# An eight-layer transformer on one core: shared PSUM bank respaced, moduli in fives, late stages begun in the stage in front

### Which function is being tuned?

```python
x = x + attn_a(ln(x))     # 16 heads of 8, causal
x = x + ffn(ln(x))        # sqrt((x @ cos(th))**2 + (x @ sin(ph))**2), the "moduli"
x = x + attn_b(ln(x))     # 16 heads of 8, RoPE on x, not causal
x = x + ffn(ln(x))
x = x + block(ln(x))      # causal linear attention, 16 heads of 64, then ln, gelu MLP 128-512-128
x = x + fp4_mlp(ln(x))    # FP4 quantise x and weights in blocks of 16; silu(gate) * up; quantise; down
x = x + attn_c(ln(x))     # one head, softmax over the queries
x = x + fp4_mlp(ln(x))
```

### What does the change do?

In STREAM, the projection of k, its splitting, the projection of v and the two halves of the moduli move to later places in the quads; the root groups grow from four items to five. The normed input of the moduli gets a tile of its own, so that X1 has room for five sums. The MLP, ATTN_C and both FP4 stages get an `early` function: their first two (FP4: three) steps are called from the last steps of the stage in front. The quantisation of the FP4 weights moves from the end of the MLP to its first steps, in three parts on VectorE, and their transposition from the start of FP4_A into the tail of the MLP, by way of PSUM bank 7. Both FP4 stages use one set of tiles.

```diff
-ROOTS = 4
+ROOTS = 5
@@ stream_order
-        at(t0 + 1.32, "k", n)
+        k_at = 1.68 if n else 1.32
+        at(t0 + k_at, "k", n)
-        for a in range(2):
+        for a, first in enumerate((1.06, k_at)):
             for i in range(4):
-                at(t0 + 1.17 + 0.44 * a + 0.11 * i, "split", n, a, i)
+                at(t0 + first + (0.11 if n or a == 0 else 0.29) + 0.11 * i, "split", n, a, i)
-        at(t0 + 3.12, "v", n)
+        at(t0 + (3.68 if n else 3.12), "v", n)
-        at(r + 1.34, "mpart", n, 0, 0)
-        at(r + 1.64, "mpart", n, 0, 1)
-        at(r + 1.95, "mtotal", n)
+        parts = (1.84, 3.10) if n < 2 * seqs - 1 else (1.34, 1.64)
+        for half in range(2):
+            at(r + parts[half], "mpart", n, 0, half)
+        at(r + parts[1] + 0.31, "mtotal", n)
-            at(r + 2.25, "mroot", n)
+            at(r + parts[1] + 0.61, "mroot", n)
-                at(r + 2.65 + 0.4 * i, "madd", lo + i)
+                at(r + parts[1] + 1.01 + 0.4 * i, "madd", lo + i)
@@ gelu_mlp (query_softmax has the same)
+    def early(which, eng, part):
+        if which == "gpsimd":
+            root(eng, part, part)
+        if which == "vector":
+            if part == 1:
+                apply(eng, 0, xn[0], tiles(X1, 0, per), 0).then_inc(xn_ready, 1)
+            measure(eng, tiles(X1, part, per), part)
@@ gelu_mlp, gpsimd
-        run_steps(g, items, 4, step, before=1)
-        if core["weights_early"]:
-            quantise_weights_g(core, g)
+            if core["weights_early"] and isinstance(s, int) and s == 3:
+                quantise_weights_g(core, g)
+            if isinstance(s, int) and s >= items:
+                core["ahead"](s - items)
+        run_steps(g, items, 4, step, before=1, first=2)
@@ gelu_mlp, vector
+        if core["weights_early"]:
+            quantise_weights_v(core, v, 0)
+            if isinstance(s, int) and s == items + 2:
+                core["ahead"](2)
-            if core["weights_early"] and isinstance(s, int) and s == items:
-                quantise_weights_v(core, v)
-        run_steps(v, items, 4, step, before=1)
+            if core["weights_early"] and isinstance(s, int) and s in (2, 3):
+                quantise_weights_v(core, v, s - 1)
+            if isinstance(s, int) and s in (items, items + 1):
+                core["ahead"](s - items)
+        run_steps(v, items, 4, step, before=1, first=2)
@@ fp4: steps 0 to 2 run ahead, on all engines
+    def go(eng, step, part):
+        if part is None:
+            run_steps(eng, items, STAGES, step, first=PARTS)
+        else:
+            step(part, part % 2, lambda k: 0 <= part - k < items)
@@ build, run
+                following = programs.get(number + 1, {}).get("early")
+                core["ahead"] = lambda part, f=following: f and f(which, eng, part)
```

More of the change, by code:

```diff
@@ L28, with run_steps @@
 NEG = -1e30
-def run_steps(eng, items, stages, step, before=2):
+def run_steps(eng, items, stages, step, before=2, first=0):
     total = items + stages - 1
@@ L41, in run_steps @@
         lo = hi = total
-    for s in range(lo):
+    for s in range(first, lo):
         step(s, s % 2, lambda k, s=s: 0 <= s - k < items)
@@ L247, in attention_stream @@
     spare = core["X1"]
-    m_xn = spare[:, 0:4]
-    m_xT = spare[:, 4:8].rearrange("p a c -> p (a c)")
-    m_squares = [spare[:, 8 + 4 * i:12 + 4 * i].rearrange("p a c -> p (a c)").rearrange("p (t c) -> p t c", t=2)
+    m_xn = sb("m_xn", [P, 4, P])
+    m_xT = spare[:, 0:4].rearrange("p a c -> p (a c)")
+    m_squares = [spare[:, 4 + 4 * i:8 + 4 * i].rearrange("p a c -> p (a c)").rearrange("p (t c) -> p t c", t=2)
                  for i in range(2)]
-    m_total = [spare[:, 16 + 4 * i:20 + 4 * i] for i in range(ROOTS)]
+    m_total = [spare[:, 12 + 4 * i:16 + 4 * i] for i in range(ROOTS)]
     angle, turns = [spare[:, 28 + 2 * i:30 + 2 * i].rearrange("p a c -> p (a c)") for i in range(2)]
@@ L535, in lengths @@
             act.wait_ge(m_total_ready, hi + 1)
[L536 removed]
+            some = spare[:, 12 + 4 * (lo % ROOTS):16 + 4 * (hi % ROOTS)]
             act.activation(some, some, ACT.Sqrt).then_inc(m_length_ready, hi - lo + 1)
@@ L967, in step @@
                 v.tensor_tensor(flat(xs), flat(xs), ps[:, DOWN + p, :], ALU.add).then_inc(down_free, 1)
-            if core["weights_early"] and isinstance(s, int) and s == items:
-                quantise_weights_v(core, v)
-        run_steps(v, items, 4, step, before=1)
-    return dict(gpsimd=gpsimd, scalar=scalar, tensor=tensor, vector=vector)
+            if core["weights_early"] and isinstance(s, int) and s in (2, 3):
+                quantise_weights_v(core, v, s - 1)
+            if isinstance(s, int) and s in (items, items + 1):
+                core["ahead"](s - items)
+        run_steps(v, items, 4, step, before=1, first=2)
+    return dict(gpsimd=gpsimd, scalar=scalar, tensor=tensor, vector=vector, early=early, parts=2, calls_ahead=True)
 LDH = 64
@@ L1056, in linear_attention, with walk @@
     USES = ("ktok", "attnT", "state", "hT", "v")
-    def walk(eng, does, order):
+    def walk(eng, does, order, last_ahead=None):
         def step(s, par, on):
@@ L1070, in step @@
                 k, what, i = event
+                if isinstance(s, int) and s == items + 1 and event == last_ahead:
+                    core["ahead"](1)
                 if on(k) and what in does:
                     does[what](s - k, i, (par - k) % 2, m + turn_of.get(event, 0))
+            if isinstance(s, int) and s == items:
+                core["ahead"](0)
+            if isinstance(s, int) and s == items + 1 and last_ahead is None:
+                core["ahead"](1)
         run_steps(eng, items, 3, step)
@@ L1304, in vector @@
                  "state": new_state, "chain": chain, "out": out, "store": store},
-             steps("phiq scores state out phik chain rest"))
-    return dict(gpsimd=gpsimd, scalar=scalar, tensor=tensor, vector=vector)
+             steps("phiq scores state out phik chain rest"), last_ahead=(TAIL, "store", 0))
+    return dict(gpsimd=gpsimd, scalar=scalar, tensor=tensor, vector=vector, calls_ahead=True)
 def query_softmax(core, items, w):
@@ L1339, in query_softmax, with early, go_ahead @@
     MEASURE, PROJECT, SCORE, SUM, ADD = range(5)
+    def early(which, eng, part):
+        if which == "gpsimd":
+            root(eng, part, part)
+        if which == "vector":
+            if part == 1:
+                apply(eng, 0, xn[0], tiles(X, 0, per), 0).then_inc(xn_ready, 1)
+            measure(eng, tiles(X, part, per), part)
+    def go_ahead(s, begins=False):
+        if isinstance(s, int) and s >= items + 1 and begins == (s == items + 3):
+            core["ahead"](s - items - 1)
     def gpsimd(g):
         def step(s, par, on):
+            go_ahead(s, True)
             if on(MEASURE):
                 root(g, s, par)
-        run_steps(g, items, 5, step, before=1)
+            go_ahead(s)
+        run_steps(g, items, 5, step, before=1, first=2)
     def scalar(act):
         def step(s, par, on):
+            go_ahead(s, True)
             if on(PROJECT):
@@ L1413, in step @@
         def step(s, par, on):
-            if on(PROJECT):
+            go_ahead(s, True)
+            fresh = not isinstance(s, int) or s > 1
+            if fresh and on(PROJECT):
                 n, p = s - PROJECT, (par - PROJECT) % 2
@@ L1422, in step @@
                 v.tensor_tensor(flat(xs), flat(xs), ps[:, OUT + p, :], ALU.add).then_inc(out_free, 1)
-            if on(MEASURE):
+            if fresh and on(MEASURE):
                 measure(v, tiles(X, s, per), par)
@@ L1443, in step @@
                 v.tensor_tensor(vs[p][:], val[p][:], over(inverse[p][:], 2, P), ALU.mult).then_inc(vs_ready, 1)
-        run_steps(v, items, 5, step, before=1)
-    return dict(gpsimd=gpsimd, scalar=scalar, tensor=tensor, vector=vector)
+            go_ahead(s)
+        run_steps(v, items, 5, step, before=1, first=1)
+    return dict(gpsimd=gpsimd, scalar=scalar, tensor=tensor, vector=vector, early=early, parts=2, calls_ahead=True)
 BLOCK = 16
@@ L1481, in weight_tiles, with quantise_weights_v @@
     return tiles_
-def quantise_weights_v(core, v):
+def quantise_weights_v(core, v, part):
     q, raw = core["fp_weights"], core["raw"]
[L1486 to L1501, removed]
+    if part == 0:
+        v.tensor_reduce(q["amax"][:], in_blocks(raw[:]), AX.X, ALU.max, apply_absolute_value=True)
+        v.drain()
+        block_scales(v, q["amax"][:], q["scale_up"][:], q["scale"][:])
+        v.drain()
+        v.reciprocal(q["inverse"][:], q["scale_up"][:])
+        v.drain()
+        v.tensor_tensor(in_blocks(q["value"][:]), in_blocks(raw[:]), over(q["inverse"][:], 2, BLOCK), ALU.mult)
+        v.drain()
+    if part == 1:
+        v.tensor_scalar(q["power"][:].bitcast(U32), q["value"][:].bitcast(U32), 0x7F800000, None, ALU.bitwise_and)
+        v.drain()
```

(96 more changed lines are left out.)

### What does the profiler show before the change?

How to read it: one execution, slowest core, us unless ns; L and a number is a source line. 1 busy time by engine, 2 the same in 40 slices (tenths; PEclk the granted TensorE clock), 3 DMA queues, 4 the chain that set the end, 5 groups by cost and what they waited for, 6 DMA issues and landing times. The chain is left out here.

```text
span 1931.9 us, 38250 instructions
## 1 busy us (share of the span) xinstructions
PE 1677.0 (87%) x13213; PEld 977.2 (51%) x13293; DVE 1386.7 (72%) x4005; ACT 1049.5 (54%) x2110; POOL 430.8 (22%) x387
## 2 busy tenths in 40 slices
PE   3899989998999989995899999999997867688676
PEld 1455545543333333332566777667775545456455
DVE  7778868787888878881666776676674588665887
ACT  1566666667677676775554445444543445343543
POOL 6333232333323342201000000000003332100232
PEclk9899999999999999998999999999998888899878
DMA  5335332222222112200000000000000000000000
GB/s 97 67 67 107 68 69 49 58 50 37 39 51 51 46 26 30 51 2 1 1 2 2 2 2 2 2 3 2 2 2 1 1 1 0 1 1 1 6 16 22
DMA packets 56699, 49.93 MB, mean 26 GB/s; under 512 B 9220, under 2 KB 54468, under 8 KB 56516
## 3 DMA queue, kind: packets, MB, share of 16 engines
q1 hardware_dynamic: 53692, 46.45, 12.4%
q10 hardware_dynamic: 2824, 1.11, 0.4%
HBM read 7.10 MB, written 2.10 MB: 5 GB/s over the span
## 5 line engine op out<-in xcount | busy, mean ns | idle before, releaser
L504 ACT ACTIVATE at_probs<-ps 128x512 f32<-128x512 f32 (+1 forms) x864 | 461.7, 581 | 214.5 <-PE ps L623 117.9
L767 DVE TENSOR_REDUCE at_M<-ps 128x1 f32<-128x512 f32 x512 | 330.2, 683 | 80.2 <-PE ps L595 79.0
L595 PE MATMUL ps<-at_KS,at_QS 96*128 96x512 bf16 (+3 forms) x1024 | 324.2, 348 | 27.1 <-DMA at_KS<-at_splitk 18.3
L620 PE MATMUL ps<-at_QS,at_KS 128*128 128x512 bf16 x944 | 301.7, 340 | 10.8 <-ACT at_probs L504 10.5
L762 DVE CUSTOM_DVE_ANT_0 at_masked<-ps,at_mask_row 128x384 bf16<-128x384 f32 (+3 forms) x512 | 228.4, 486 | 64.8 <-PE ps L595 63.9
L640 PE MATMUL ps<-at_probs,at_V 128*9 128x512 f32 (+3 forms) x2048 | 228.5, 518 | 7.0 <-ACT at_probs L504 4.9
L595 PEld LDWEIGHTS ps<-at_KS,at_QS 96*128 96x128 bf16 x1024 | 93.5, 99 | 243.7 <-DVE at_M L767 102.6
L620 PEld LDWEIGHTS ps<-at_QS,at_KS 128*128 128x128 bf16 x1024 | 100.1, 98 | 80.8 <-ACT at_probs L504 26.4
L1260 DVE SCALAR_TENSOR_TENSOR la_phiq<-ps,la_ezq 128x512 f32<-128x512 f32 x64 | 44.1, 690 | 112.1 <-ACT la_ezq L1111 112.1
L1688 PE MATMUL ps<-gate_up,fp_xT 128*128 128x352 f32 x256 | 106.7, 572 | 2.5 <-ACT fp_xT L1612 2.5
L849 POOL TENSOR_TENSOR la_rstd<-la_vare,mhalf 128x4 f32<-128x4 f32 x16 | 16.1, 1007 | 415.1 <-DVE la_vare L844 415.1
(11 more groups left out here) (259 smaller groups left out, 3380.6 us busy)
## 6 DMA issues: line engine op xcount, KB each, us to landing
at_QS<-at_splitq SPq DMA_DIRECT2D x288, 64.0 KB
at_KS<-at_splitk SPq DMA_DIRECT2D x279, 64.0 KB
out<-X SPq DMA_DIRECT2D x8, 256.0 KB, 2.3
at_QS<-at_nmT ACTq DMA_DIRECT2D x64, 8.0 KB
at_KS<-at_splitk ACTq DMA_DIRECT2D x9, 64.0 KB
w_raw<-fp_weights SPq DMA_DIRECT2D x1, 560.0 KB, 5.9
w_wv<-L_attn_a_wv SPq DMA_DIRECT2D x1, 512.0 KB, 10.4
w_wo<-L_attn_a_wo SPq DMA_DIRECT2D x1, 512.0 KB, 6.2
```

The costliest lines, as they stand in the source:

```text
L504: act.activation(v(probs[u % 8][:]), v(src), ACT.Exp, scale=layers[layer(n)]["scale"])\
L595: last = pe.matmul(ps[:, FIRST + U % 3, o * stride:o * stride + width], QS[n % 2][0:SHIFT_AT, h, qt * P:(qt + 1) * P], KS[n % 2][0:SHIFT_A ...
L620: last = pe.matmul(ps[:, SECOND + u % 3, c:c + width], KS[n % 2][:, h, kt * P:(kt + 1) * P], QS[n % 2][:, h, 512 - width:512], start=True, ...
L767: v.tensor_reduce(M[gq % 2][:, heads[0]:heads[-1] + 1, qt], src, AX.X, ALU.max).then_inc(max_free, 1)
```

### What were the times without the change?

| what | value |
|---|---|
| time, median of 3 | 1932.71 us |
| the profiled execution's own time | 1933.66 us |
| its span | 1931.9 us |
| TensorE busy | 1677.0 us (87%) |
| VectorE busy | 1386.7 us (72%) |
| ScalarE busy | 1049.5 us (54%) |
| GpSimd busy | 430.8 us (22%) |
| mean granted TensorE clock | 0.955 |
| granted clock at 1460 to 1470 us (MLP begins) | 0.63 |
| granted clock at 1530 to 1540 us (FP4_A begins) | 0.61 |
| granted clock at 1680 to 1690 us (ATTN_C begins) | 0.71 |
| granted clock at 1780 to 1790 us (FP4_B begins) | 0.74 |

### Faster or slower?

The kernel now needs 1.8% less time.

The kernel takes 1901.84 us (median of 4 runs, 1901.81 to 1903.53) against 1932.72 us for the kernel before (median of 4), 31 us less. The ratio estimated from all runs is 0.9824, with a 95% interval of 0.9806 to 0.9842; the two medians give 0.984, at its upper end. The forecast was 1899 us, in a range of 1884 to 1914 us.

What follows compares the result with a forecast made beforehand. TensorE, busy 18.74 of 20 us, bounds the stream; at late borders nothing is full and TensorE waits for the first norm or quantisation. Borders 24 + moduli 6 + shared bank 4 = 34 us less: 1899 us, range 1884 to 1914 us.

Steps and rivals of the forecast that it cites:

- The borders: Starts of the four stages behind linear attention: early norms and quantisations cut TensorE's idle time by 3.9, 8.1, 3.8 and 7.2 us.
- Early work in the tails: Ends of the stages in front of the borders: VectorE work pushed into these tails costs about 3 us.
- clock: Four late borders: a shorter pause keeps the clock up, estimated at 4 us won over all four.
- Moduli in fives: Stream: groups of five save two square-root stops, 9 us, less longer roots and a tail root; taken as 6 us.
- the root in the tail: Stream's end: the last root goes behind the final exponentials, where no table must come back; costs about 2 us.
- The shared bank: Stream: TensorE idles 1.3 us in the slice at 740 us; spreading the bank's uses wins part, 4 us.
- The rival: Stream queues out of step, 1 us per 64 quads; early steps delay urgent VectorE work; 1977 us; slower: 0.03.

### Why was the prediction right in the total, and wrong in its terms?

The kernel ended 31 us lower, where 34 us were forecast. The program runs a stream (the attention and moduli layers, to 900 us), linear attention (LIN), a gelu MLP, FP4_A, ATTN_C and FP4_B. An item of the stream is one sequence in one attention layer, worked through in four quads of heads. The main cause is twofold, and each half was measured alone: the late stages' first steps done in the stage in front (ratio 0.9923 with these early steps alone, 15 us), and the new places of the moduli's two halves in the attention stream (ratio 0.9912 by themselves, 17 us). The forecast had put 24 us on the first, 6 us on groups of five for the square roots, and 4 us on all of the spacing. The total was near by luck: three wrong sizes cancelled.

**The borders, 23 us before clock and tails: right in size.** The forecast let about 1 us of TensorE's idle time stay at each start. TensorE's idle times before the first transpose of the MLP, FP4_A, ATTN_C and FP4_B fell from 4.98, 7.02, 4.76 and 8.20 to 1.16, 2.10, 0.61 and 3.20 us. From the last addition of one stage to the first large matmul of the next the four borders gave 4.26, 7.96, 4.11 and 7.03 us, 23.4 us, against 3.9, 8.1, 3.8 and 7.2 us forecast, and the same to 0.1 us in a kernel with the early steps alone. The forecast's 8.1 us does not follow from its own terms: 7.02 us less 1 us, plus 1.2 us for turning the weights, is 7.2 us, so its sum was 22 us and the second border gave 0.8 us more than its reasons said.

**Early work in the tails, 3 us lost: too small; clock, 4 us won: did not come as a sum.** Inside the four stages the kernel with the early steps alone took 1.97, 3.79, 2.14 and -0.95 us more, 7 us net lost where the two terms together were to win 1 us. Here a step of the forecast failed, that the work pushed into the tails fills gaps and costs about 3 us: an early step also stands in VectorE's in-order queue ahead of the addition that ends the stage. The timeline of the changed kernel at the end of ATTN_C shows TensorE's last products and VectorE's last instructions:

```profile
1749.34 7.31 PE L1453 MATMUL ps<-qs_vs,qs_E 128*128 128x128 f32 x64
...
1757.45 0.42 DVE L1825 SCALAR_TENSOR_TENSOR fp_grid<-fp_power,fp_value 128x256 f32<-128x256 bf16 x1
1757.95 0.42 DVE L1827 SCALAR_TENSOR_TENSOR fp_level<-fp_power,fp_grid 128x256 f32<-128x256 bf16 x1
1758.29 0.24 DVE L1833 BATCH_NORM_AGGREGATE fp_meanvar<-fp_stats 128x2 f32<-128x6 f32 x2
1758.62 0.69 DVE L1473 TENSOR_TENSOR X<-X,ps 128x512 f32<-128x512 f32 x1
```

The products end at 1749.34 + 7.31 = 1756.65 us, and the last addition (L1473) starts at 1758.62 us, 1.97 us later, behind the quantisation for FP4_B. In the kernel before it started 0.04 us behind the products, which ended at 1773.86 + 7.31 = 1781.17 us:

```profile
1773.86 7.31 PE L1405 MATMUL ps<-qs_vs,qs_E 128*128 128x128 f32 x64
...
1781.21 0.69 DVE L1422 TENSOR_TENSOR X<-X,ps 128x512 f32<-128x512 f32 x1 [2.89 <-PE ps L1405]
```

At the end of the MLP the same wait is 1.27 us in the changed kernel (products to 1510.57, addition at 1511.84 us):

```profile
1506.81 3.76 PE L962 MATMUL ps<-w_w,mlp_up 128*128 128x128 f32 x32
...
1511.84 0.69 DVE L988 TENSOR_TENSOR X<-X,ps 128x512 f32<-128x512 f32 x1 [0.16 <-issue]
```

At the end of FP4_A the early norm for ATTN_C holds up the second-last addition, and TensorE waits for it before its last products, in the changed kernel:

```profile
1646.45 1.38 POOL L1659 TENSOR_TENSOR fp_rounded<-fp_level,fp_scale 128x704 f32<-128x704 f32 x1 [4.31 <-DVE fp_level L1827]
1646.47 2.22 DVE L857 TENSOR_SCALAR qs_xn<-X,qs_meanvar,qs_rstd 128x128 f32<-128x128 f32 x4
...
1650.42 0.41 DVE L1818 TENSOR_TENSOR X<-X,ps 128x256 f32<-128x256 f32 x1
...
1650.88 2.93 PE L1775 MATMUL ps<-down,fp_hT 128*128 128x128 f32 x12 [1.46 <-DVE X L1818]
```

The products' own input was ready at 1650.01 us, at the end of ScalarE's last copy of it, so about 0.9 us of the 1.46 us are the addition's. That makes 4.1 us of waits in the changed kernel, where the four stages give back 5.5 us net. No run placed the early steps behind the additions, so this cause is read from the traces. The norm here took 2.22 us beside GpSimd's product, where it takes 1.11 us alone. As for the clock, the MLP began at a granted clock of 1.00 (its four first transposes took 0.66 us in place of 1.09 us at 0.50), but ATTN_C began at 0.50 as before: 1.12 us for its four transposes, and the eight small matmuls of its first projection (L1444) took 1.91 us at 0.52 where they had taken 1.09 us at 0.97. Over whole stages the mean granted clock was 0.96, 0.87, 0.95 and 0.81 before and 1.00, 0.87, 0.94 and 0.88 in the changed kernel; FP4_B, with the largest rise, is the one of the four that became shorter (by 2.18 us). What the clock gave or took in sum at the borders was not isolated.

**Moduli in fives, 6 us: too large, and for a wrong reason.** Groups of five alone gave a ratio of 0.999 (0.998 to 0.9999), 1 us in the stream; groups of four put back in the changed kernel made no difference to be seen (0.9818 against 0.9824), where its trace is 2.9 us longer in the stream and 2.8 us shorter in the stream's tail. A stop (the pause of the exponentials for a collected root and its two table loads) less in the middle was worth about 3 us by the lengths of the quads (three stops of 6.6, 4.7 and 6.1 us before, two of 8.4 and 6.0 us with fives alone), since each of the two left is longer. The step that the fives would put the last root behind the last exponentials was wrong: with fives at the old places the table load still stood among them, at 878.95 us. It was the later place of the halves that moved the root, at four as at five, and the last item took 49.25 us in place of 55.08 us. What the forecast had for the root in the tail, behind the last quad (2 us), was 5.2 us: 1.4 us for the root ahead of ScalarE's copy, 0.9 us for the output products at a granted clock of 0.50 in place of 1.00, and 2.9 us because GpSimd's late additions ran beside VectorE's last norm. These are taken from the starts of the rows.

**The shared bank, 4 us: too small, and the largest error.** The small transposes, projections and moduli share one PSUM bank, and the forecast put 4 us on spreading them. It took TensorE's idle share of an ordinary slice (1.3 of 20 us) as the bound and guessed that a small part was to be had, without asking what TensorE waited for. In a non-causal item two waits were most of its idle time: 1.07 us behind VectorE's reading of the transposed sums, which also made the scores late and VectorE idle (1.44 us), and 0.56 us behind ScalarE's squares. Moving the halves alone cut a non-causal item from 57.79 to 55.97 us, and TensorE's idle time in it from 2.78 to 0.74 us. A causal item, which had neither wait, became 0.5 us longer by it (a wait of 0.32 us behind VectorE is new in it), and 0.1 us longer with all of the new places. Of the 20.1 us that the halves alone gained between the first and the last quad's copy, 14.7 us are in the first seven non-causal items, and 5.8 us in the last one, where the last root went too. Moving the projection of v alone gained nothing (ratio 1.0017, 1.0008 to 1.0027, most of it in LIN, which was not changed), and moving k, v and the halves together (ratio 0.9922) gained no more than the halves alone: it is not evenness as such that paid, but taking two operations out of the place where they waited. k was not moved alone.

**The rival** (queues out of step at 1 us a quad, and early steps in front of urgent VectorE work, so that only 20 us of the borders' gain stays; 1977 us) did not occur as a whole. Its second half did: the early steps alone were worth 15 us. Its first was seen in small, when v alone was moved: one quad 1.06 us shorter and the next 0.60 us longer.

So the total fell in the middle of the range because three sizes were off against each other: borders 8 to 9 us too high, fives about 5 us too high, spacing (with the last root that it moved) more than 10 us too low. The 2 us by which LIN is longer belong to none of the terms: LIN was not changed, in the kernel with the early steps alone it has its old length to 0.05 us, and in those with another stream it is 1.5 to 4.7 us longer, with a mean granted clock of 0.82 to 0.90 in its first 40 us in place of 0.92. That the low stretch is the whole cause was read from the traces, and not tested by an experiment.

### What carries over to other kernels?

Where in-order engines share one buffer, look for the use that stands right behind a use that another engine frees late: moving such a use, and one that itself made another wait, paid here (17 us), and moving a neighbour alone gained nothing. Work drawn ahead into the tail of the stage in front stands in front of what ends that stage if it comes first in the same engine's queue: here 23 us were won at four starts and 7 us lost inside the stages. Placing it behind is worth a try that nobody made here. And when several moves are made at once, time each alone: three terms of this forecast were wrong by 5 to 13 us, and their sum hid it.

### What did the runs show of the hardware?

VectorE's normalising instructions waited for GpSimd's additions. Four normalising instructions of VectorE (128x128 f32 each, from SBUF to SBUF) took 1.11 us alone, 2.05 us beside one GpSimd addition of 1.26 us and 3.98 us beside three of 3.70 us together. The additions kept their length (1.26 us alone), and so did two VectorE reductions out of PSUM that ran beside GpSimd (1.29 us at 585.05 us in the kernel before, 1.27 us at 573.28 us without GpSimd). The Trainium skill, page "SBUF — State Buffer", section "SBUF: two separate sides", says that the two engines share one pair of ports, which a GpSimd instruction, or a VectorE instruction that uses two ports, takes for its whole length as an exclusive lock. By that rule, the traces agree: the norm grew by nearly the length of the additions, 0.94 us for 1.26 us and 2.87 us for 3.70 us.

The length of an unchanged stage moved with what ran in front. LIN took 537.19 us in the kernel before, and up to 4.67 us more in kernels that differ from it only in the stream or by early steps in other stages. Its first 14 products took 6.28 us at a granted clock of 1.00 in the kernel before and 7.97 us at 0.79, partly at the lower of the two levels (2.4 and 1.2 GHz), in the changed kernel with groups of four.

The load of ScalarE's table was 1.28 us each time, for the root as for the exponential; the Trainium skill, page "ScalarE: Activation LUTs", section "What ACT_TABLE_LOAD costs", has about 1283 ns for every set, and the traces agree. The section adds about 1380 ns of draining to each switch; no such pause shows here, as the root starts at 880.24 us behind a load that ends at 880.23 us, and the load 0.03 us behind the exponential in front (groups of five alone). But a root amid the exponentials cost the stream 4.7 to 6.6 us in the kernel before, by the lengths of its quads, where ScalarE's own three rows are 4.5 us.
